# Normalised tokens brought into transposed form by DMA instead of by TensorE

**Profiler page.** How to read it: one execution, slowest core, us unless ns; L and a number is a source line. 1 busy time by engine, 2 the same in 40 slices (tenths; PEclk the granted TensorE clock), 3 DMA queues, 4 the chain that set the end, 5 groups by cost and what they waited for, 6 DMA issues and landing times.

```text
span 2908.9 us, 36979 instructions; the slowest of 8 cores (2898.7 to 2908.9 us)
## 1 busy us (share of the span) xinstructions
PE 2438.2 (84%) x13327; PEld 1124.0 (39%) x13546; DVE 1371.8 (47%) x2734; ACT 1502.0 (52%) x1951; POOL 330.7 (11%) x552
## 2 busy tenths in 40 slices
PE   4978889999998748777888989999999999698773
PEld 2545565566665513223333333333333333222221
DVE  3266666565554433456554554553444343222326
ACT  3222232223332202435565776778878888599650
POOL 0000000000000001322121211211110111011001
PEclk9989999999999969988998999999999999899885
DMA  9035342121111045543444333333233232212110
GB/s 295 17 80 131 92 105 66 62 85 58 51 52 37 23 123 156 147 126 119 130 126 137 111 119 124 113 104 124 88 101 130 77 106 75 93 41 71 45 45 29
DMA packets 152832, 277.18 MB, mean 95 GB/s; under 512 B 16657, under 2 KB 107793, under 8 KB 151122
## 3 DMA queue, kind: packets, MB, share of 16 engines
q1 hardware_dynamic: 140576, 248.55, 26.5%
q0 software_dynamic: 10240, 25.70, 4.0%
q10 hardware_dynamic: 1842, 0.54, 0.1%
HBM read 223.89 MB, written 67.37 MB: 100 GB/s over the span
## 4 chain that ended last, share of the span: by engine, by line
PE 62%; DVE 17%; DMA 10%; ACT 5%; issue 4%; POOL 1%; SPq 1%; ACTq 0%; DVEq 0%; POOLq 0%
PE AVB L1467 13%; PE SB L1437 9%; PE SA L766 7%; PE AV L807 6%; PE FB L1160 6%; ACT attB L1444 4%; DMA RB<-r_scr 3%; PE FA L568 3%; PE FA L583 3%; PE FB L1306 3%; DVE bnst L279 3%; PE FB L1235 3%; DMA r_scr<-DN 3%; DVE ff L371 1%; DVE lntA L302 1%
## 5 line engine op out<-in xcount | busy, mean ns | idle before, releaser
L1444 ACT ACTIVATE attB<-SB,negCB 128x1024 bf16<-128x1024 f32 (+3 forms) x1152 | 1153.4, 1062 | 429.4 <-PE SB L1437 424.7
L1467 PE MATMUL AVB<-attB,VB 128*65 128x512 bf16 (+3 forms) x2304 | 678.0, 377 | 44.3 <-DVE U L1487 27.6
L1437 PE MATMUL SB<-qrB,krB 64*128 64x512 bf16 (+3 forms) x2304 | 440.7, 377 | 35.7 <-ACT attB L1444 20.2
L775 ACT ACTIVATE attA<-SA,cst 128x256 bf16<-128x256 f32 x272 | 125.7, 466 | 399.4 <-PE SA L766 365.9
L1467 PEld LDWEIGHTS AVB<-attB,VB 128*65 128x65 bf16 x2304 | 225.0, 114 | 260.3 <-issue 140.6
L1437 PEld LDWEIGHTS SB<-qrB,krB 64*128 64x128 bf16 x2304 | 118.0, 93 | 496.6 <-issue 495.2
L1160 PE MATMUL FB<-BT,wrB 128*128 128x512 bf16 x965 | 275.6, 394 | 18.5 <-DVE kst L1132 8.3
L766 PE MATMUL SA<-qbA,XT 128*128 128x256 bf16 (+1 forms) x2176 | 276.2, 272 | 0.3
L807 PE MATMUL AV<-Va,attA 128*128 128x512 bf16 x997 | 266.0, 388 | 4.2 <-issue 1.0
L766 PEld LDWEIGHTS SA<-qbA,XT 128*128 128x128 bf16 x2176 | 210.8, 99 | 78.0 <-issue 2.7
L1456 POOL TENSOR_SCALAR_AFFINE_SELECT attB<-attB 128x256 bf16<-128x256 bf16 (+1 forms) x256 | 121.9, 480 | 974.7 <-ACT attB L1444 974.3
(11 more groups left out here) (156 smaller groups left out, 2263.1 us busy)
## 6 DMA issues: line engine op xcount, KB each, us to landing
xp<-x SPq DMA_DIRECT2D x64, 512.0 KB, 4.6
xs<-xp SPq DMA_DIRECT2D x32, 512.0 KB, 4.1
wrB<-wk_b_s SPq DMA_DIRECT2D x16, 1024.0 KB, 6.4
wrB<-wq_b_s SPq DMA_DIRECT2D x16, 1024.0 KB, 5.9
wrB<-wv_b_s SPq DMA_DIRECT2D x16, 1024.0 KB, 6.0
RB<-r_scr POOLq DMA_DIRECT2D x64, 256.0 KB, 3.6
wrB<-wo_b_s SPq DMA_DIRECT2D x16, 1024.0 KB, 5.9
xtB<-xs SPq DMA_DIRECT2D x32, 512.0 KB, 5.4
```

What stands on the lines that cost most here:

```text
L775: ex = E("scalar", lambda e_: e_.activation(a[:, qo:QA], bk[:, qo:QA], AF.Exp, bias=negC[:, par:par + 1]), mm, neg_ok[c], *att_free[sl])
L1437: mm = E("tensor", lambda e_, h=h: e_.matmul(bk[:, h, qo:512], kr[64 * h:64 * h + 64, s, kc * 128:(kc + 1) * 128], qr[64 * h:64 * h + 64, ...
L1444: ex = E("scalar", lambda e_: e_.activation(att[:, sl, :, qo:512], bk[:, :, qo:512], AF.Exp, bias=negC[i % 2][:, pr:pr + 1]), mm, neg_ok[i ...
L1467: mm = E("tensor", lambda e_, h=h: e_.matmul(AV[0:65, h, qo:512], VB[:, kc, 2 * pr + h, :], att[:, sl, h, qo:512], start=(n == 0), stop=(n ...
```

**Timings so far.**

| what | before |
|---|---|
| profiled execution | 2910.48 us |
| span of its slowest core | 2908.9 us |
| PE busy | 2438.2 us, 84% |
| VectorE busy | 1371.8 us, 47% |
| ScalarE busy | 1502.0 us, 52% |
| ScalarE exponentials of phase B | 1152 of 1062 ns, 1153.4 us busy |
| loads of V weights (wrB<-wv_b_s) | x16, 1024.0 KB, 6.0 us to landing |

**Computes.**

```python
x = x + attn_a(layernorm(x), w_q, w_k, w_v, w_o)       # causal, one head of 1024
x = x + ffn(layernorm(x), Win, bin_, W1, b1, W2, b2, Wout, bout)
x = x + attn_b(layernorm(x), Wq, Wk, Wv, Wo, gamma, beta)
x = x + ffn(layernorm(x), ...)

def attn_b(x, Wq, Wk, Wv, Wo, gamma, beta):            # 16 heads of 64, causal
    q, k, v = (einsum('bsd,hde->bhse', x, W) for W in (Wq, Wk, Wv))
    attn = softmax(where(causal, q @ k.T / sqrt(64), -inf))
    y = x + (attn @ v).reshape(B, S, 1024) @ Wo
    return (y - mean(y)) * rsqrt(var(y) + 1e-3) * gamma + beta
def ffn(x, ...):                                       # 1024 -> 64, each 1 -> 16 -> 1, 64 -> 1024
    s = x @ Win + bin_
    g = einsum('btmh,mh->btm', relu(s[..., None] * W1 + b1), W2) + b2
    return g @ Wout + bout
```

**Modification.** A transfer can be issued as a transposing one. A quarter of BT is now written by one such transfer straight from b_scr (128 tokens x 1024 features, 256 KB), on the same queue (SyncE's) as the loads before, with a semaphore of its own for each quarter; the PE transposes, the PSUM bank and the eviction of these 32 tiles are gone. A transfer is queued behind the V piece that frees its quarter. The hold on the first load of a chunk, which kept it behind the FFN's own transposes for the sake of the shared slots, is gone as well. The FFN's transposes stay as they were.

```diff
-    def DL(delay, out, in_, sem, *after, eng="sync"):
+    def DL(delay, out, in_, sem, *after, eng="sync", turn=False):
+        assert eng == "sync" or not turn
         sem.n += 16
         tok = (sem, sem.n)
+        def start(e_):
+            if turn:
+                return e_.dma_start_transpose(out=out, in_=in_)
+            return e_.dma_start(out=out, in_=in_)
         def go():
 ...
-            p.queue_at(eng, lambda e_: e_.dma_start(out=out, in_=in_), sem, 16, tok[1])
+            p.queue_at(eng, start, sem, 16, tok[1])
 ...
-    bsem = [dsem("bt0"), dsem("bt1")]
+    bsem = [dsem(f"bt{i}") for i in range(4)]
 ...
     def bt_pieces(n):
-        st = {}
         def load(t):
-            i, free = cx.lnt_slot()
             r0 = n * 512 + t * 128
-            st[t] = (i, DL(0.5, lnt[:, i, :], dr["b_scr"][r0:r0 + 128, :], bsem[i], free))
-            yield 0.0
-        def tr(t):
-            i, tok = st[t]
-            st["e", t] = yield from cx.transpose_tile(
-                i, tok, BT[:, :, t * 128:(t + 1) * 128],
-                ("vector", ev_eng(n))[t % 2], bt_free[t])
-            bt_ok[n] = [st["e", j] for j in range(t + 1)]
-        return ([(0.0, lambda t=t: load(t)) for t in range(4)],
-                [(0.85, lambda t=t: tr(t)) for t in range(4)])
+            tok = DL(0.5, BT[:, :, t * 128:(t + 1) * 128], dr["b_scr"][r0:r0 + 128, :],
+                     bsem[t], bt_free[t], turn=True)
+            bt_ok[n] = (bt_ok.get(n) or []) + [tok]
+            yield 0.0
+        return [(0.0, lambda t=t: load(t)) for t in range(4)]
 ...
-    def with_next_bt(seq_v, n, after=None):
+    def with_next_bt(seq_v, n):
         if n >= NQ2:
             return seq_v
-        ld, tr = bt_pieces(n)
-        if after is not None:
-            ld = [ld[0] + (after,)] + ld[1:]
+        ld = bt_pieces(n)
         head, v = seq_v[:-4], seq_v[-4:]
-        return (head + ld[0:2] + v[0:2] + tr[0:1] + ld[2:3] + v[2:3] + tr[1:2] + ld[3:4]
-                + v[3:4] + tr[2:4])
+        return head + v[0:1] + ld[0:1] + v[1:2] + ld[1:2] + v[2:3] + ld[2:3] + v[3:] + ld[3:]
 ...
-    ld, tr = bt_pieces(0)
-    start = ld[0:2] + tr[0:1] + ld[2:3] + tr[1:2] + ld[3:4] + tr[2:4]
-    Filler(cx, start + kq + with_next_bt(v, 1)).rest()
+    Filler(cx, bt_pieces(0) + kq + with_next_bt(v, 1)).rest()
 ...
-                main = ld + kq + with_next_bt(v, i + 2, f_tr)
+                main = ld + kq + with_next_bt(v, i + 2)
```

More of the change, by code:

```diff
@@ L1374, in prev_pieces @@
         engs = ("vector", "vector" if m >= 3 else "scalar")
-        seen = []
         for g in range(2):
@@ L1379, in prev_pieces @@
                        lambda tok, g=g: stored(g, tok))
-            seen.append(cx.ffn_tr)
             f[0] = f[0][:2] + (2.5,)
             chain += f
-        return [(0.0, load)], ops, chain, seen[1]
+        return [(0.0, load)], ops, chain
     krsem = [dsem("kr0"), dsem("kr1")]
@@ L1532, in emit_phase_b @@
         if i >= 1:
-            ld, ops, chain, f_tr = prev_pieces(i - 1)
+            ld, ops, chain = prev_pieces(i - 1)
         if i + 1 < NQ2:
@@ L1562, in emit_phase_b @@
         fill.rest()
-    ld, ops, chain, _ = prev_pieces(NQ2 - 1)
+    ld, ops, chain = prev_pieces(NQ2 - 1)
     Filler(cx, ld + ops[0] + ops[1], chain).rest()
```

**Forecast.** The prediction took TensorE to set the pace in the second half, once chunks are long. It summed 2931 - 19 + 5 = 2917, a little less for relieved VectorE and ScalarE: 2914 us, range 2892 to 3000.

**Outcome.** The kernel now needs 1.5% more time.

The changed kernel took 2977.89 us (median of 4 runs) against 2931.93 us for the kernel before: ratio 1.0148, 95% interval 1.0088 to 1.0208. It is slower by about 1.5%; the prediction said 2914 us. Ratios here leave disturbed executions out, so that a ratio can differ a little from that of two medians.

The account below looks back on a forecast made before the run.

Parts of the forecast that it names:

- the 11.4 us between the last V and the first K matmul: At chunk ends, attention and the FFN chain fill this gap, so a transfer landing after 3.1 us is nearly hidden.
- slow transposing transfers in series: Transfers into BT take 15 us, not 3.1; four outlast the gap by 15 us at seven boundaries: 3020 us; slower had 0.35.
- The gain: Removing BT's PE transposes saves at most about 19 us of TensorE: 24 tiles at 0.80 us; eight others lie in waits.
- The allowance for latency: The last BT quarter's transfer must wait for the last V matmul; 5 us added over the shorter chunks.

**Why the prediction was wrong.**

**The main cause, which the prediction did not price.** The prediction was 2914 us, a gain; the changed kernel lost 1.5%. It became slower because the change took out the hold on the last four V pieces of a chunk. The hold was tied to the first load of BT, which stood ahead of these pieces in the filler's list, and kept all of them back until the FFN's second group of PE transposes had been issued. The kernel before, without this hold (and with staging slots of its own for BT), took 1.0174 times its time (1.0142 to 1.0206), all that the change lost (1.0148, 1.0088 to 1.0208). The changed kernel with plain transfers took 1.0171 times (1.0135 to 1.0206), and the same kernel with the hold put back, and nothing else, 1.0005 (0.9987 to 1.0022). The hold together with the transposing transfers was not run.

**How the hold acts.** The filler fixes the order of TensorE's instructions when the program is built. With the hold, V pieces are left to stand between the FFN's steps of chunk i-1, which wait for VectorE. Without it they are used up, and the FFN's second half comes last. TensorE meets its steps too early, and the attention behind them in its program waits too. On core 3 its waits for lntB (the normalised tokens that the FFN transposes) and ff (its hidden values) went from 76 to 132 us in phase B, and the chunk that ends near 2000 us became 19.0 us longer. At the last five of the seven chunk boundaries 10 to 13 us passed on core 3 from the last V to the first K matmul before, 29 to 38 us in the changed kernel, 25 to 35 us in the kernel before without the hold, and 9 to 12 us with plain transfers and the hold put back.

**Part of it is the clock.** In the last 27 us of that chunk the granted clock was 0.68, where it had been 1.00. After the 4.91 us wait for lntB a pair of attention matmuls took 1.06 us, and 0.59 us some 9 us later: the two levels are 1.2 and 2.4 GHz. The Trainium skill (TensorE: Matmul & The Clock Gate, What's actually happening) says that the array's clock follows how busy it has lately been; the trace agrees, the low stretches begin behind the two idle ones (0.50 from 1994.6 to 2000.4 us, 0.51 from 2009.5 to 2014.4). TensorE was busy 10.5 us in these two, so that an estimate of what the clock cost there is half of it, some 5 of the 19.0 us.

**The step that failed.** The prediction read the 11.4 us between the last V and the first K matmul, filled by attention and the FFN chain, as a gap that is there whatever happens, wide enough to hide a transfer. But this gap is made by the order that the change rewrites: it became 31.4 us at the end of the chunk near 2000 us, and a loss instead of a cover. Of the 11.4 us, 1.6 were moreover the transposes of BT that the change removes. The hold had been put down to the shared slots, and its removal has no term in the sum of the prediction; it cost 1.7%, which is some 50 us.

**The rival that it named, slow transposing transfers in series (3020 us), was wrong.** They landed after 4.8 us, not 15, and with plain transfers in their place the changed kernel was as slow (1.0171, 1.0135 to 1.0206). Its sum does not follow from its terms either: four of 15 us in series outlast a gap of 11.4 us by 49 us, not by 15.

**The gain held, within its interval.** The prediction counted 19 us of TensorE time for the transposes of 24 tiles of 128 tokens, the others lying in waits. With seven of eight transposes taken out of the kernel before, in its own order, the time fell by 13 us (5 to 22), where 24 tiles at 0.80 us give 17 us for seven eighths.

**The allowance for latency was too small.** The prediction gave 5 us to the wait for transfers that can start only when the last V matmul has read a quarter of BT. With the hold back and plain transfers, TensorE waited 8 to 18 us longer for transfers in phase B than before, by core (median 12). On core 3 it was 52.0 us against 33.9, in three waits: two by 1130 us (38.6 us together) and one of 13.4 us at the chunk boundary after them, where no chain of FFN work stands between the last V and the first K piece. Behind it there is no such wait on that core: the later chunks do hide the transfer.

**Why the hold gave back the loss but no gain is open in part.** Against the 15 us that the transposes of 24 tiles are worth (13 us times 8/7) stand these 12 us, and 12 to 17 us by core (median 15) that TensorE waited longer for lntB and ff. The latter did not grow where seven of eight transposes were taken out but their places in the order were kept (76.6 us together on core 3, against 76.2 before), so the order, and not the work, seems to make them. These waits partly replace others and do not add up to the measured time; no run isolated either.

**What to carry to other kernels.**

Where a program fixes the order of an engine's instructions, a change that removes work also changes what stands between the waits of the rest; compare the order of the instructions at the stage ends before pricing what was removed. A gap in the trace of before covers a new latency only if the change leaves the order that makes the gap. Small pieces of independent work, and a hold that saves them up for a chain of short dependent steps, can be worth more than the time that removing them gives back: here 1.7% against about 0.5%.

**What was not expected of the hardware.**

A transposing transfer of 256 KB occupied its issuing queue for 1.26 us at the median on core 0, a plain one into BT at the same places for 0.53 us, and a plain load into lntB before for 0.32 us. The changed kernel has 33,280 more packets under 512 bytes than the kernel before (49,937 against 16,657), 1,040 for each transfer; but with plain transfers, which also write BT in pieces of 256 bytes, there were nearly as many (49,425), so that they come from the layout of BT and not from the transposition. With the transposing transfers alone the HBM reads counted fell, by 8.39 MB, just the 32 times 256 KB that they read. Within the intervals none of this could be seen in the time.
